# Full attention over 2048 tokens in float32: both heads of a pair in one step, on row and column tiles of TensorE

**Profile.** One profiled execution on the slowest core, in us unless ns is written; L12 is line 12 of the kernel. 1 busy time (PEld: TensorE's weight loads), 2 busy tenths in 40 slices (PEclk: granted clock), 3 DMA queues, 4 the chain that ended last, 5 costly groups with the idle time before them and its releaser, 6 DMA issues. The chain is left out here.

```text
span 5544.1 us, 201581 instructions
## 1 busy us (share of the span) xinstructions
PE 5142.9 (93%) x75644; PEld 3903.1 (70%) x75644; DVE 4342.7 (78%) x6069; ACT 4001.1 (72%) x8339; POOL 2482.2 (45%) x2258
## 2 busy tenths in 40 slices
PE   4699999999999599999999999996999999999998
PEld 2477777777777377777777777775677777777776
DVE  4687887878877588888888888887787778877886
ACT  2477777777777377777777777775777777777776
POOL 0466666666666402021020210202566666666665
PEclk8899999999999799999999999998999999999999
DMA  0323232322222100000000000002222222232222
GB/s 14 82 67 78 62 80 66 80 67 74 76 71 72 31 1 3 3 2 3 1 3 1 3 3 2 1 1 54 58 75 73 73 67 76 68 79 64 76 66 74
DMA packets 192069, 256.42 MB, mean 46 GB/s; under 512 B 55586, under 2 KB 83400, under 8 KB 191560
## 3 DMA queue, kind: packets, MB, share of 16 engines
q1 hardware_dynamic: 191816, 253.30, 17.8%
HBM read 46.60 MB, written 1.05 MB: 9 GB/s over the span
## 5 line engine op out<-in xcount | busy, mean ns | idle before, releaser
L1327 POOL TENSOR_TENSOR f_qk<-f_prod 128x1024 f32<-128x1024 f32 x392 | 931.2, 2375 | 599.9 <-PE ps L779 563.9
L1182 DVE TENSOR_TENSOR f_prod<-ps,f_tab 128x2048 f32<-128x2048 f32 x392 | 880.1, 2286 | 396.2 <-ACT f_sq L1016 396.2
L767 PE MATMUL ps<-f_wqkv,f_xs 128*128 128x512 f32 x2372 | 1119.0, 602 | 26.2 <-ACT f_xs L996 15.6
L1827 DVE TENSOR_REDUCE b_mx<-ps 128x1 f32<-128x512 f32 x1028 | 685.3, 688 | 190.7 <-PE ps L1556 184.5
L1703 ACT ACTIVATE b_p_hi<-ps 128x512 fp32r<-128x512 f32 x1024 | 614.3, 600 | 283.0 <-PE ps L1564 271.0
L1358 POOL TENSOR_TENSOR f_qk<-f_qk,f_stat 128x1024 f32<-128x1024 f32 x392 | 738.0, 1904 | 32.9 <-POOL f_stat L1351 32.9
L1822 DVE TENSOR_TENSOR b_p_lo<-ps,b_p_hi 128x512 fp32r<-128x512 f32 x1024 | 684.5, 683 | 53.2 <-ACT b_p_hi L1703 50.5
L1564 PE MATMUL ps<-ident,b_pr 128*128 128x128 f32 x4096 | 636.8, 278 | 87.2 <-DVE b_p_lo L1822 65.0
L1720 ACT ACTIVATE b_pr<-ps,b_nm 128x512 f32<-128x512 f32 x1024 | 699.7, 689 | 0.4 <-issue 0.4
L767 PEld LDWEIGHTS ps<-f_wqkv,f_xs 128*128 128x128 f32 x2372 | 416.2, 192 | 388.7 <-issue 375.1
L1564 PEld LDWEIGHTS ps<-ident,b_pr 128*128 128x128 f32 x4096 | 471.7, 141 | 304.3 <-DVE b_p_lo L1822 256.5
(11 more groups left out here) (201 smaller groups left out, 10382.8 us busy)
## 6 DMA issues: line engine op xcount, KB each, us to landing
f_vbd<-f_vtok SPq DMA_DIRECT2D x1176, 128.0 KB
f_vbd<-f_vtok SPq DMA_DIRECT2D x784, 64.0 KB
f_wqkv<-in_Wqkv SPq DMA_DIRECT2D x42, 512.0 KB, 4.3
f_wo<-in_Wo SPq DMA_DIRECT2D x14, 512.0 KB, 4.0
f_w<-in_W SPq DMA_DIRECT2D x14, 341.0 KB, 3.0
f_tabs<-in_tabs SPq DMA_DIRECT2D x2, 2048.0 KB
f_w<-in_W SPq DMA_DIRECT2D x28, 64.0 KB
b_w<-in_b_Wkv SPq DMA_DIRECT2D x18, 64.0 KB, 2.0
```

Of the source, the lines that this page charges most:

```text
L767: last = pe.matmul(dst[:, 512 * half:512 * half + 512], xs[:, j * P:(j + 1) * P], w, start=True, stop=True)
L1182: v.tensor_tensor(prod[u][:], src.unsqueeze(2).broadcast_to([P, H, 2, DH]), tab[j % 2][:, u].unsqueeze(1).broadcast_to([P, H, 2, DH]), ALU ...
L1327: pool.tensor_tensor(qk[j % 2][u][:].rearrange("p h (s c) -> p h s c", s=2), plain, swapped, ALU.add) \
L1827: v.tensor_reduce(mx[:, i % 2, b:b + 1], ps[:, b, :], axis=AX.X, op=ALU.max).then_inc(bank_max.sem, 1)
```

**Old kernel.**

| what | value |
|---|---|
| median of three executions | 5546.33 us (5543.03 to 5546.79) |
| the profiled execution, its own time | 5546.02 us |
| span of the profiled execution | 5544.1 us |
| busy share of the span, TensorE / VectorE / ScalarE / GpSimd | 93% / 78% / 72% / 45% |
| mean granted clock of TensorE over the span | 0.979 |

**Reference program.**

```python
# T = 2048 tokens, DIM = 128, H = 16 heads, DH = 64
xn = ln_w * layernorm(layernorm(x)) + ln_b
q, k, v = heads(xn @ Wq), heads(xn @ Wk), heads(xn @ Wv)      # 16 x 2048 x 64
q = 8 * q * rsqrt(mean(q * q) + 1e-8) * q_gamma               # per token and head
k = 8 * k * rsqrt(mean(k * k) + 1e-8) * k_gamma
dots = einsum("bhid,bhjd->bhij", q, k)                        # 2048 x 2048 per head
attn = softmax(dots, axis=-1)
out = einsum("bhij,bhjd->bhid", attn, v)
x = x + merge_heads(out) @ Wo
```

**Change tried.** One step now holds both heads of a pair and one query tile, 128 steps in all, and the splits into high and low parts are gone. The scores are plain float32 products of 64 rows, head 0 on rows 0 to 63 of TensorE and head 1 on rows 64 to 127, each against 512 keys. They are made in two parts of 1024 keys; VectorE copies each part of each head from PSUM to SBUF and takes the maximum in the same instruction, which frees the banks before the exponentials. ScalarE then takes the exponentials in place in SBUF, 1024 columns at a time. The transposed probabilities of each head have one bank, which ScalarE copies out once (VectorE for the last of four). The values are plain float32 products with 128 columns, head 0 in columns 0 to 63 of TensorE and head 1 in columns 64 to 127, both into one bank. The functions that are replaced stand above; of the diff the new core is shown. `add_result` is done per step, `store_tile` is a copy of one projected tile that moves from ScalarE to VectorE, `lay_out` transposes q and k for both heads at once (8 banks a pair where there were 16).

```diff
+    KB = 4
+    NKB = NT // KB
+    PROJECTED = NT // 2
+    LAID_FROM = 11
...
-        pr = [sb(f"pr{i}", [P, T]) for i in range(2)]
-        v2 = sb("v2", [P, NT, 2, 2, DH], F32R)
-        p_hi = [sb(f"p_hi{i}", [P, NT, QG, P], F32R) for i in range(2)]
-        p_lo = [sb(f"p_lo{i}", [P, NT, QG, P], F32R) for i in range(2)]
-        mx = sb("mx", [P, 2, NKB])
-        nm = sb("nm", [P, 2])
-        rs = sb("rs", [P, 4, QG, NKB])
-        ri = sb("ri", [P, 2, 2, QG])
-        cT = sb("cT", [P, 2, QG * P])
+        pr = [sb(f"pr{i}", [P, 2, T]) for i in range(2)]
+        pT = sb("pT", [P, NT, 2, P])
+        mx = sb("mx", [P, 2, 2, 2])
+        nm = sb("nm", [P, 2, 2])
+        rs = sb("rs", [P, 4, 2, 2])
+        ri = sb("ri", [P, 2, 2])
+        cT = sb("cT", [P, P])
...
+    def following(pair, e, i):
+        return (pair, e, i + 1) if i + 1 < NT else (pair + 1, 1 - e, 0)
...
+    def score(pe, step, parity, i, part):
+        copied.wait(pe, step * 4 + 2 * part)
+        settle(pe)
+        for b in range(2):
+            for h2 in range(2):
+                rows = slice(DH * h2, DH * h2 + DH)
+                first = 1024 * part + 512 * b
+                last = pe.matmul(ps[:, 2 * h2 + b, :], qT[parity][rows, i * P:(i + 1) * P],
+                                 kT[parity][rows, first:first + 512], start=True, stop=True)
+        last.then_inc(s_ps.sem, 1)
+    def transpose_probabilities(pe, step, i, b):
+        for h2 in range(2):
+            exp_sb.wait(pe, step * 4 + 2 * (b // 2) + h2 + 1)
+            if b:
+                pT_sb.wait(pe, step * 6 + 2 * (b - 1) + h2 + 1)
+            else:
+                last_pT_sb.wait(pe, (step - 1) * 2 + h2 + 1)
+            for k in range(KB):
+                t = KB * b + k
+                last = pe.transpose(ps[:, PT_BANK + h2, k * P:(k + 1) * P],
+                                    pr[i % 2][:, h2, t * P:(t + 1) * P], ident[:])
+            last.then_inc(pT_ps.sem, 1)
+    def values_bank(pe, parity, b):
+        for k in range(KB):
+            t = KB * b + k
+            for h2 in range(2):
+                last = pe.matmul(ps[DH * h2:DH * h2 + DH, C_BANK, 0:P],
+                                 qkv[parity][:, t, 2 * P + DH * h2:2 * P + DH * h2 + DH], pT[:, t, h2, :],
+                                 start=(t == 0), stop=(t == NT - 1), skip_group_check=True)
+        last.then_inc(pv.sem, 1)
+    def values(pe, step, parity, b):
+        if b == 0:
+            c_sb.wait(pe, step + 1)
+        if b < NKB - 1:
+            pT_sb.wait(pe, step * 6 + 2 * b + 2)
+            last_pT_sb.wait(pe, step * 2 + 2)
+        settle(pe)
+        values_bank(pe, parity, b)
...
+    def tensor_step(pe, pair, e, i, hq):
+        step = pair * NT + i
+        before = e if i else 1 - e
+        next_pair, next_e, next_i = following(pair, e, i)
+        tiles = (2 * i, 2 * i + 1) if i < PROJECTED else ()
+        done = (pair + 1) * NT
+        if i == 0:
+        if i == 1:
+            pe.wait_ge(wo_ld[e], hq * 16 + 16)
+            settle(pe)
+        if i == NT - 1:
+            dup_sb.wait(pe, next_pair * 2 * NKB + 2 * NKB)
+        score(pe, step + 1, next_e, next_i, 0)
+        if laid_out(i - 1):
+            dup_sb.wait(pe, (pair + 1) * 2 * NKB + laid_out(i - 1)[-1] + 1)
+        transpose_probabilities(pe, step, i, 0)
+        if tiles:
+            y_sb.wait(pe, 2 * step)
+            qkv_sb.wait(pe, done + tiles[0])
+            project_tile(pe, 1 - e, tiles[0], O_BANK)
+        values(pe, step - 1, before, NKB - 1)
+        transpose_probabilities(pe, step, i, 1)
+        score(pe, step + 1, next_e, next_i, 1)
+        values(pe, step, e, 0)
+        project_out(pe, step - 1, before, 0, done + min(2 * i + 1, NT))
+        transpose_probabilities(pe, step, i, 2)
+        project_out(pe, step - 1, before, 1, None)
+        values(pe, step, e, 1)
+        transpose_probabilities(pe, step, i, 3)
+        values(pe, step, e, 2)
+        if tiles:
+            y_sb.wait(pe, 2 * step + 2)
+            project_tile(pe, 1 - e, tiles[1], O_BANK)
+        for h2, j in enumerate(laid_out(i)):
+            last_pT_sb.wait(pe, step * 2 + h2 + 1)
+            lay_out(pe, pair + 1, 1 - e, j, PT_BANK + h2)
...
+    def exponentials(act, step, i, h2, part):
+        neg_max.wait(act, step + 1)
+        piece = pr[i % 2][:, h2, 1024 * part:1024 * part + 1024]
+        act.activation(piece, piece, ACT.Exp, bias=nm[:, i % 2, h2:h2 + 1],
+                       accum_out=rs[:, i % 4, h2, part:part + 1]).then_inc(exp_sb.sem, 1)
+    def store_probabilities(act, step, b, h2):
+        pT_ps.wait(act, step * 8 + 2 * b + h2 + 1)
+        pv.wait(act, step * 4 + b + 1)
+        act.activation(pT[:, KB * b:KB * b + KB, h2, :],
+                       ps[:, PT_BANK + h2, :].rearrange("p (a c) -> p a c", c=P), ACT.Copy).then_inc(pT_sb.sem, 1)
+    def store_result(act, step):
+        pv.wait(act, step * 4 + 8)
+        o_ps.wait(act, 2 * step + 2)
+        act.activation(cT[:], ps[:, C_BANK, 0:P], ACT.Copy).then_inc(c_sb.sem, 1)
+    def scalar_step(act, pair, e, i):
+        step = pair * NT + i
+        next_i = following(pair, e, i)[2]
+        for b in range(2):
+            for h2 in range(2):
+                store_probabilities(act, step, b, h2)
+        store_result(act, step - 1)
+        for h2 in range(2):
+            store_probabilities(act, step, 2, h2)
+        for h2, part in ((0, 0), (1, 0), (0, 1), (1, 1)):
+            exponentials(act, step + 1, next_i, h2, part)
...
+    def copy_scores(v, step, i, h2, part):
+        s_ps.wait(v, step * 2 + part + 1)
+        pT_ps.wait(v, (step - 2) * 8 + 8)
+        v.tensor_scalar(pr[i % 2][:, h2, 1024 * part:1024 * part + 1024],
+                        ps[:, 2 * h2:2 * h2 + 2, :].rearrange("p b n -> p (b n)"), 1.0, None, ALU.mult, ALU.max,
+                        accum_out=mx[:, i % 2, h2, part:part + 1]).then_inc(copied.sem, 1)
+    def negate_maximum(v, step, i):
+        copied.wait(v, step * 4 + 4)
+        v.tensor_reduce(nm[:, i % 2, :], mx[:, i % 2, :, :], axis=AX.X, op=ALU.max, negate=True) \
+            .then_inc(neg_max.sem, 1)
+    def store_tile(v, pair, parity, t):
+        if t == 0:
+            pv.wait(v, (pair - 1) * NT * 4 + 4)
+        qkv_ps.wait(v, pair * NT + t + 1)
+        v.tensor_copy(qkv[parity][:, t, :], ps[:, O_BANK, 0:3 * P]).then_inc(qkv_sb.sem, 1)
...
+    def vector_step(v, pair, e, i):
+        step = pair * NT + i
+        next_i = following(pair, e, i)[2]
+        for h2 in range(2):
+            copy_scores(v, step + 1, next_i, h2, 0)
+        if i < PROJECTED:
+            store_tile(v, pair + 1, 1 - e, 2 * i)
+        for h2 in range(2):
+            copy_scores(v, step + 1, next_i, h2, 1)
+        negate_maximum(v, step + 1, next_i)
+        add_result(v, step - 1, (i - 1) % NT)
+        for h2 in range(2):
+            pT_ps.wait(v, step * 8 + 6 + h2 + 1)
+            pv.wait(v, step * 4 + 4)
+            v.tensor_copy(pT[:, NT - KB:NT, h2, :], ps[:, PT_BANK + h2, :].rearrange("p (a c) -> p a c", c=P)) \
+                .then_inc(last_pT_sb.sem, 1)
+        if i < PROJECTED:
+            store_tile(v, pair + 1, 1 - e, 2 * i + 1)
+        for h2, j in enumerate(laid_out(i)):
+            store_laid_out(v, pair + 1, 1 - e, j, PT_BANK + h2)
+        if i in (2, 4, 6, 8):
+            sum_squares(v, pair + 1, i // 2 - 1)
+        if i == 8:
+            mean_squares(v, pair + 1)
...
```

More of the change, by code:

```diff
@@ L1436, in build_full_attention @@
     normed, xT_ps, xT_sb = sem("b_normed"), sem("b_xT_ps"), sem("b_xT_sb")
-    consts, half_set, gam_set, summed = sem("b_consts"), sem("b_half"), sem("b_gam"), sem("b_summed")
+    consts, half_set, gam_set, zeroed = sem("b_consts"), sem("b_half"), sem("b_gam"), sem("b_zeroed")
     w_ld = [sem(f"b_w_ld{i}") for i in range(2)]
-    N_CONSTS = 8
+    wo_ld = [sem(f"b_wo_ld{i}") for i in range(2)]
+    N_CONSTS = 6
     class Count:
@@ L1486, in sync, with laid_out @@
                 sp.dma_start(w[pair % 2][:, u, :], src).then_inc(w_ld[pair % 2], 16)
[L1489 to L1507, removed]
+            if pair:
+                if pair >= 3:
+                    o_ps.wait(sp, 2 * NT * (pair - 2) + 2)
+                sp.dma_start(wo[1 - pair % 2][:], d["b_Wo"][(pair - 1) * P:pair * P, :]) \
+                    .then_inc(wo_ld[1 - pair % 2], 16)
+    def following(pair, e, i):
+        return (pair, e, i + 1) if i + 1 < NT else (pair + 1, 1 - e, 0)
+    def laid_out(i):
+        return range(2 * (i - LAID_FROM), 2 * (i - LAID_FROM) + 2) if LAID_FROM <= i < LAID_FROM + 4 else ()
     def tensor(pe):
-        for s in (qkv_ps, dup_ps, s_ps, pT_ps, pv_kt, o_ps):
+        for s in (qkv_ps, dup_ps, s_ps, pT_ps, pv, o_ps):
             s.start(pe)
+        pe.wait_ge(zeroed, 1)
+        for b in range(NKB - 1):
+            values_bank(pe, 1, b)
         pe.wait_ge(normed, 1)
@@ L1518, in tensor @@
         for t in range(NT):
[L1519 to L1524, removed]
```

(234 more changed lines are left out.)

138 lines of the change are left out of this document (32 added, 106 removed).

**Effect.** Faster: a run takes 1.3% less time than it did.

The kernel after takes 5477.66 us (median of four, 5473.69 to 5478.10), the kernel before in the same comparison 5546.26 us: a ratio of 0.9874, 95% interval 0.9861 to 0.9887, or 69 us less. The spans of the two profiled executions differ by 67.8 us (5544.1 and 5476.3 us).

The account below looks back on a forecast made before the run. TensorE's own work was taken to bound the step: 13.4 us plus 0.4 us of waits, 13.8 us against 14.8 us. Saving 1.0 us on 128 steps, 128 us, gives about 5420 us, 8 in 10 between 5260 and 5620.

Parts of the forecast that it names:

- The step before: Full attention, kernel before: two units that one new step replaces, 7.4 us each, put at 14.8 us.
- the step after: Full attention, new step: 13.4 us of TensorE's work plus 0.4 us of waits, 13.8 us, saving 1.0 us each.
- the transposition that waits for the low part on VectorE: Kernel before: TensorE's transposition waits for the low part on VectorE, which waits for ScalarE's copy; no size given separately.
- TensorE's own work: New step: scores, values, transpositions, projections and layout on TensorE together take 13.4 us.
- Scores: New step on TensorE: 16 records on two rows of tiles, 3.5 us, and some 0.8 us more.
- The 0.8 us for a second head that starts late and an end that nothing covers: Scores of a step: second head starts a record late and nothing covers the end, some 0.8 us.
- Values: New step on TensorE: 64 records with column tiles overlapping fully, 4.0 us.
- Transpositions: New step on TensorE: 32 transpositions at some 0.12 us, 3.8 us.
- Projections and layout: New step on TensorE: projections and layout together, 1.3 us.
- The waits: New step: 0.4 us added because the chain through ScalarE and VectorE, about 12.5 us, lies just under TensorE's work.
- The strongest way to slower: New step: chain and TensorE's order interlock, hand-overs cost TensorE again; 15.7 us a step, about 5660 us; slower 0.22.

**Why the prediction was right, and where its numbers were off.**

**The direction.** The forecast was faster, 5420 us, with 14.8 us before and 13.8 us after for a step. The measured time is 5477.66 us against 5546.26 us, inside the range of 5260 to 5620 us, with a gain of 69 us where 126 us were forecast. The step before was in truth 14.71 us and the step after 14.04 us: 0.09 us less and 0.24 us more than forecast, 42 us over 128 steps; the rest of the shortfall lies outside the loop.

**The main cause** is that TensorE lost most of its waits, while its work got no smaller. In the stretch from 2300 to 2900 us it is busy for 557.9 of 600 us before and 589.9 us after. Of the 14.71 us for two units it was busy 13.7 us and idle 1.03 us; of the 14.04 us of a step it is busy 13.8 us and idle 0.24 us. The idle time is 0.79 us less and the work 0.12 us more (the profile models the ends of matmuls, so the split is rough). Two runs show the difference in kind. With the value products of the low part left out of the kernel before, about 1.85 us of TensorE's work for two units, it took 5484.57 us, and only 0.48 us for two units came back. With most of the projection left out of the kernel after, 0.52 us of its work a step, it took 5409.15 us, and 0.51 us came back, all of it. Before, TensorE waited for others; after, others wait for it.

**What TensorE had waited for.** The prediction named the transposition that waits for the low part on VectorE, 20.2 us of the 600. That was one of two; the other are the scores, which wait for ScalarE's exponentials:

```profile
L1555 PE MATMUL ps<-b_k_hi,b_q 128*128 128x512 f32 x323 | 149.6, 463 | 9.9 <-ACT b_pr L1720 9.6
```

With the subtraction taken off VectorE and the wait off TensorE, the kernel before came down to 5491.27 us only, 0.45 us for two units, because the scores then waited 24.7 us of the 600 for ScalarE, whose exponentials held the score banks. The change removes both: VectorE's busy time for a step goes from 12.1 to 8.2 us and ScalarE's from 11.4 to 7.9 us (shares of the stretch times 14.71 and 14.04 us), and the copy with maximum frees the score banks at once.

**Where it had waited** is as telling. Counted from the first negated maximum to the last, TensorE stood still for 123 us before, and 85 us of this lie in the first four of the 16 units of each head. There it has scores and transpositions but hardly a value product (none in the second and third unit), and the products come later: some 66 in the last unit, which takes 17.9 us where a unit in the middle of a head, without projection, takes 6.3 to 6.7 us. With the subtraction left out, 87 us of idle time stay, 85 us of them in the same four units. In the new order every step has a whole step's value products, at a change of heads too, and 22 us stay, 20 us of them at the changes of the pair. Two units in the middle of a head, without projection, took 13.0 us, and such a step now takes 12.85 us, so little of the 0.67 us was won there. No run changed the order of the heads alone, so how much this brought by itself is not shown.

**TensorE's own work was put 0.47 us too low**, 13.4 us where the timeline has 13.87 us, in four terms that partly cancel:

- Scores: forecast 4.3 us, measured 3.84 us. The 0.8 us for a second head that starts late and an end that nothing covers was mostly not there. With both products of head 0 ahead of those of head 1 the kernel took the same time, 5474.69 us, and the records still started in pairs, 13 ns apart: a tile's records run beside the other tile's even when they come two products later.
- Values: forecast 4.0 us, measured 4.1 us. Full overlap on column tiles was the right call, and it was needed: with four products of one head in a row a bank took 0.49 us longer and the kernel 5719.48 us, slower than before the change.
- Transpositions: forecast 3.8 us, measured 4.05 us.
- Projections and layout: forecast 1.3 us, measured 1.9 us: two halves of the output projection at 0.41 us, one projected tile of 0.79 us a step on average, and 0.26 us for the layout.

The last two share, in part, a cause that the prediction left out, the price of a change of shape. In this timeline of the kernel after (start and duration in us), transpositions and the projected tile (L1515) use the whole array, scores and values use tiles:

```profile
2466.19 0.91 PE L1515 MATMUL ps<-b_w,b_xT 128*128 128x384 f32 x2
2467.04 1.99 PE L1535 MATMUL ps<-b_kT,b_qT 64*128 64x512 f32 x8
2468.95 1.09 PE L1548 MATMUL ps<-ident,b_pr 128*128 128x128 f32 x8
2469.88 0.81 PE L1515 MATMUL ps<-b_w,b_xT 128*128 128x384 f32 x2
2470.62 1.09 PE L1556 MATMUL ps<-b_pT,b_qkv 128*64 128x128 f32 x16
2471.65 1.09 PE L1548 MATMUL ps<-ident,b_pr 128*128 128x128 f32 x8
2472.67 1.99 PE L1535 MATMUL ps<-b_kT,b_qT 64*128 64x512 f32 x8
```

Eight transpositions take 0.93 us from start to start where the projected tile follows, and 1.02 us where products on tiles follow. The projected tile takes 0.74 us behind transpositions; the first one, which stands behind values, takes 0.85 us. So a change costs some 0.09 us ahead of it and up to 0.11 us behind it, and twelve changes a step are between 1.1 and 2.4 us of the 14.04, an estimate from these rows; it wasn't tried apart. The Trainium skill, in TensorEngine Tiling, section Key Properties, says that a change of tiling mode drains TensorE, and that tiles work independently of each other; this trace agrees with both, and puts 0.09 to 0.2 us on the first.

**The waits** were put at 0.4 us a step and came to about 0.17 us (14.04 less 13.87), nearly all of it where the pair of heads changes. That the forecast step of 13.8 us came within 0.24 us is therefore in part luck: the work was put 0.47 us too low and the waits 0.23 us too high. The strongest way to slower, that the chain through ScalarE and VectorE would interlock with TensorE's order and cost 15.7 us a step, didn't happen: ScalarE's copies of the transposed banks wait 265.3 of 600 us for TensorE, and not the other way round.

**Outside the loop** the prediction counted nothing. The loop gives 85.3 us (0.67 us times 128, where 1.0 us times 128 was forecast), and 17.5 us are given back. The first negated maximum comes 6.4 us later, since the scores start 1.7 us later and it now waits for two parts of them and four copies. From the last one to the addition of the attention's result it takes 7.6 us instead of 3.2 us. And the window stack behind, which the diff doesn't touch, takes 1722.4 us from that addition to its own last addition, instead of 1715.7 us. Of these 6.7 us some 5 us arise in the first 150 us and 1.3 us in the last 20 us; in the stretch from 70 to 80 us after the addition the granted clock of TensorE is 0.81 instead of 0.97. What causes this wasn't tried.

**What to carry to other kernels.**

When several engines stand within a few per cent of each other, taking work from one of them returns little (0.48 of 1.85 us here), and a change that relieves all the others at once returns TensorE's idle time and no more: price it as the idle time, not as the work that disappears. See also where in a loop the idle time lies: here 85 of 123 us lay at the starts of heads, where one kind of work had not begun. On tiles of TensorE, count the changes of shape beside the columns, and keep runs of one tile short: here four records in a row cost nothing, eight cost half a microsecond. Copying scores out of PSUM in the instruction that takes their maximum buys the banks early, and the exponentials from SBUF then run without holding anybody.

**What the hardware showed that was not expected.**

A subtraction on VectorE with both operands in SBUF took up to 4.68 us (median 0.68 us), where the same size with one operand in PSUM never took over 0.69 us; it made a kernel with a wait less 1.4% slower. All 72 slow ones of 1024 ran beside GpSimd's large operations, and the longest are about as long as one of these (4.57 us for its subtraction of the values); the 56 that ran beside GpSimd's 128x64 operation alone (10.55 us) were not slow, nor were 32 that had begun before GpSimd's operation did. At the start of the attention in the kernel after, a VectorE instruction of 16 elements a row takes 1.99 us and ends with GpSimd's fill of a tile (1863.12 + 1.99 and 1861.57 + 3.51 us), where its four other executions take 0.17 us:

```profile
1861.57 3.51 POOL L1790 MEMSET b_pT<- 128x4096 f32 x1
...
1863.12 1.99 DVE L186 TENSOR_SCALAR small<-small 128x16 f32<-128x16 f32 x1
```

The Trainium skill, in SBUF — State Buffer, section SBUF: two separate sides, describes a pair of ports that VectorE and GpSimd lock for a whole instruction, and counts a VectorE instruction with two SBUF inputs among the cases when GpSimd reads SBUF. The slow subtractions agree with it. The 16-element instruction has one input and the fill reads nothing; it agrees only if it ran in one of the two-port modes that the section also names, and no run here shows that.
